# A four-layer network in one kernel: the last 512 tokens of its second feed-forward computed with every expert

## The chip, the cores and the metric

The kernel runs on one core of a Trainium2 chip. The metric is device time in microseconds, the median over runs; smaller is better. PE is the matrix engine, DVE the vector engine, ACT the scalar engine, POOL the GpSimd engine, SP the engine that only issues transfers.

## The reference

A batch of 4 sequences of 1024 tokens of 128 features passes four residual layers, `x = x + layer(layernorm(x))`: a gated scan, a feed-forward with 8 experts of which each token takes one, an attention, and a feed-forward with 16 experts of which each token takes four. What is touched is the last one, and the placing of some steps in the attention:

```python
def _L1_attn_ref(q, wq, wk, wv, wo):                 # per sequence
    Q, K, V = q @ wq.T, q @ wk.T, q @ wv.T
    attn = softmax(Q @ K.T / SCALE)                  # 1024 x 1024 scores
    out = transpose(attn @ V, (0, 2, 1)).reshape(B, S, D)
    return out @ wo.T

def _L1_ffn_ref(hidden_states, router_w, router_b, w1, b1, w2, b2):   # E = 16, K = 4
    probs = softmax(hidden_states @ router_w + router_b)
    topw, topi = top_k(probs, K)
    c = combine matrix: for each token its 4 weights, divided by their sum, 0 for the other 12 experts
    for each expert e:
        hmid = gelu(x @ w1[e] + b1[e])               # 128 -> 256
        acc = acc + (hmid @ w2[e] + b2[e]) * c[:, e] # 256 -> 128
```

## The kernel before

A tile is 128 tokens; a sequence (a "batch" b, 0 to 3) is 8 tiles. Every engine has its own program, written in order by hand, and waits on semaphores that the others raise; nothing is reordered. Products are made in three float16 passes (high times high, high times low, low times high), which `product` (L1442 to L1446) issues.

**The second feed-forward** sorts the tokens by expert, batch by batch. `dispatch(b)` (L609) on POOL issues 32 indirect transfers, one for each of 8 tiles and 4 choices, which write normalised rows to `xs_scratch` in the chip's memory at sorted places (line L618). A sorted batch has 32 x 128 rows and at most 15 padding tiles, so 47 tiles, taken as 12 quads of 4 tiles; four batches make 48 quads. For each quad SP transposes the rows in (`rows_in`, L500), PE multiplies with the weights of each tile's expert, whose number it reads from a table (`hidden1` L1594 and `output1` L1613), ACT takes the GELU twice (to float32 L781, to float16 L783), DVE subtracts the two (L1392) and adds the halves of the output (L1401), and SP stores the quad in `ys_scratch` (L506). `collect(b)` (L621) on POOL waits until all quads of the batch are stored and issues 32 indirect transfers that bring each token's four output rows back (L629, to `stage_a` for batches 0 and 2, to `stage_b` for 1 and 3). POOL's program at the end is dispatch 0 to 3 and then collect 0 to 3. `combine(b, t)` (L1403) on DVE adds the four rows of tile t with their weights to `x` (L1408, four linked instructions); it waits for the gathers of a pair of tiles. Where a combine stands in DVE's program is fixed: tile t of batch b after quad `COMBINE_AT[b] + t`, with `COMBINE_AT = (23, 33, 42)`, and what is left after the last quad. SP writes results out at the end (L512).

**The attention** runs batch by batch: `queries_keys`, then `scores_and_values` on PE with `maxima` on DVE (a row maximum L1227, a diagonal matrix of it L1234), then `shifted_scores` on PE with `probabilities` on ACT, DVE and POOL. Between these steps the output of the first feed-forward is gathered and added to `x` (`weighted_sum`, L1176), its statistics taken, and the next blocks of 512 tokens normalised (L653), turned by PE (`turned_block`) and split (L721 on ACT, L1170 on DVE). A block is half a batch; blocks 4 to 7 belong to batches 2 and 3. POOL subtracts the low half of the second feed-forward's first weights in one instruction (L602) and fetches rows of the first feed-forward meanwhile.

## Time and profile before

| | |
|---|---|
| median of 3 runs | 760.97 us (755.95, 760.97, 761.57) |
| the profiled execution's own time | 756.19 us |
| its span, first to last instruction | 754.4 us |
| PE busy | 498.5 us (66%) |
| DVE busy | 507.5 us (67%) |
| ACT busy | 399.4 us (53%) |
| POOL busy | 378.8 us (50%) |
| mean granted PE clock | 0.853 |

The profile names, for each instruction, its start, its duration and, where its engine stood idle before it, what ended the idle time. `stage_b<-ys_scratch,pos` reads: written stage_b, read ys_scratch at the places in pos. `xT_hi`, `s_hi` and the like are the rows that dispatch sends; buffer numbers are left out.

### The profile page before, as it was taken

The numbers are of one execution on the slowest core, as the hardware profiler recorded it, in microseconds if no ns is written. First come the engines' busy times: TensorE is split into PE (matmuls) and PEld (weight loads), VectorE is DVE, ScalarE is ACT, GpSimd is POOL, SyncE is SP. The second block draws the span as 40 slices with busy tenths as digits, with TensorE's granted clock in tenths as the row PEclk, the third lists the DMA queues.
The fourth block names the chain that finished last, engine by engine and source line by source line (L and its number), as shares of the span: only waits on it lengthen the run. The fifth ranks groups of instructions, "written<-read, shape, count | busy, mean of one in ns | idle before, by whom it ended". The sixth has DMA issues, their size and how long they took to land. (4 is left out here: it accounts for less than half of the span.)

```text
span 754.4 us, 16189 instructions
## 1 busy us (share of the span) xinstructions
PE 498.5 (66%) x5469; PEld 394.8 (52%) x5480; DVE 507.5 (67%) x1342; ACT 399.4 (53%) x767; POOL 378.8 (50%) x371
## 2 busy tenths in 40 slices
PE   2463640899985681976969856678989687988100
PEld 1231640789873230733737546567888576877100
DVE  4589984467796677776798865767655457676422
ACT  3574640356556481576575754487667455566000
POOL 4000047500700388122047577775887777777774
PEclk9987555899999696998999978799999899899655
DMA  8993003722312003110001133157889669988321
GB/s 238 405 419 135 1 25 110 258 70 80 110 54 84 0 22 108 40 56 2 2 22 50 43 74 77 52 154 145 176 181 159 148 150 169 179 181 186 104 65 51
DMA packets 122908, 86.51 MB, mean 115 GB/s; under 512 B 60401, under 2 KB 110273, under 8 KB 122833
## 3 DMA queue, kind: packets, MB, share of 16 engines
q1 hardware_dynamic: 112592, 64.49, 31.3%
q0 software_dynamic: 10240, 20.99, 11.6%
q8 instruction: 50, 0.82, 0.4%
q14 instruction: 26, 0.21, 0.1%
HBM read 26.72 MB, written 46.14 MB: 97 GB/s over the span
## 5 line engine op out<-in xcount | busy, mean ns | idle before, releaser
L1626 PE MATMUL ps<-w_parts,h_parts 128*128 x384 | 84.1, 284 | 32.8 <-DVE h_parts L1392 25.2
L1392 DVE TENSOR_TENSOR h_parts<-h,h_parts 128x512 f16<-128x512 f32 x96 | 66.2, 690 | 53.7 <-ACT h_parts L783 53.0
L1444 PE MATMUL ps<-wB,w_hi 128*128 128x128 f16 x384 | 87.0, 227 | 11.2 <-issue 5.6
L781 ACT ACTIVATE h<-ps 128x512 f32<-128x512 f32 x96 | 57.7, 601 | 57.4 <-PE ps L1611 54.3
L1611 PE MATMUL ps<-sel,c_rows 128*128 128x128 f16 x384 | 86.5, 225 | 0.0
L1445 PE MATMUL ps<-wB,w_hi 128*128 128x128 f16 x384 | 86.3, 225 | 0.0
L1446 PE MATMUL ps<-wB,w_lo 128*128 128x128 f16 x384 | 86.2, 225 | 0.0
L1627 PE MATMUL ps<-w_parts,h_parts 128*128 x384 | 77.1, 226 | 0.0
L629 POOL DMA_INDIRECT stage_a<-ys_scratch,pos x64 | 66.0, 1031 | 19.5 <-issue 19.5
L629 POOL DMA_INDIRECT stage_b<-ys_scratch,pos x64 | 64.0, 1001 | 20.4 <-issue 20.4
L574 POOL DMA_INDIRECT xs_scratch<-h,pos x16 | 17.0, 1063 | 99.0 <-DVE pos L1103 94.5
L1626 PEld LDWEIGHTS ps<-w_parts,h_parts 128*128 128x128 f16 x384 | 38.6, 101 | 43.4 <-issue 36.1
L618 POOL DMA_INDIRECT xs_scratch<-s_hi,pos x32 | 33.6, 1049 | 48.3 <-DVE pos L1312 38.8
L783 ACT ACTIVATE h_parts<-ps 128x512 f16<-128x512 f32 x96 | 57.2, 596 | 0.0
L1715 PE MATMUL ps<-v_hi,stage_b 128*128 128x130 f16 x256 | 48.4, 229 | 7.5 <-DVE h_parts L1340 7.5
L773 ACT COPY ysb<-ps 128x256 f32<-128x256 f32 x96 | 36.7, 382 | 29.6 <-PE ps L1628 27.2
L1163 DVE SCALAR_TENSOR_TENSOR s_lo<-ps,s_hi 128x512 f16<-128x512 f32 x48 | 32.5, 688 | 29.4 <-ACT s_hi L737 29.4
L737 ACT ACTIVATE s_hi<-ps 128x512 f16<-128x512 f32 x48 | 28.3, 594 | 41.6 <-PE ps L1541 41.3
L618 POOL DMA_INDIRECT xs_scratch<-xT_lo,pos x32 | 41.3, 1291 | 15.7 <-issue 9.5
L1716 PE MATMUL ps<-v_lo,stage_b 128*128 128x130 f16 x256 | 48.4, 227 | 0.0
L1717 PE MATMUL ps<-v_hi,h_parts 128*128 128x130 f16 x256 | 48.2, 227 | 0.0
L1444 PEld LDWEIGHTS ps<-wB,w_hi 128*128 x384 | 38.6, 100 | 16.5 <-issue 13.6
(288 smaller groups left out, 1936.8 us busy)
## 6 DMA issues: line engine op xcount, KB each, us to landing
xs_scratch<-ysb SPq DMA_DIRECT2D x30, 512.0 KB, 11.9
ys_scratch<-ysb SPq DMA_DIRECT2D x60, 256.0 KB, 2.4
xs_t<-xs_scratch SPq DMA_DIRECT2D x12, 256.0 KB, 3.1
x<-in_L_attn_x_dram SPq DMA_DIRECT2D x4, 512.0 KB, 6.1
stage_a<-in_L_ffn_W_dram SPq DMA_DIRECT2D x1, 2048.0 KB, 8.6
stage_b<-in_L_ffn_W_dram SPq DMA_DIRECT2D x1, 2048.0 KB, 14.5
stage_a<-in_L_ffn_w_dram SPq DMA_DIRECT2D x1, 2048.0 KB, 10.8
stage_b<-in_L_ffn_w_dram SPq DMA_DIRECT2D x1, 2048.0 KB, 16.4
```

Source lines behind the costliest of these rows:

```text
L618: nc.gpsimd.indirect_dma_start(xs1_dram[b], bass.IndirectOffsetOnAxis(pos1[:, b, t * K1 + k:t * K1 + k + 1], 0), xn16[b][:, t, :], None).t ...
L629: nc.gpsimd.indirect_dma_start(yg1[b % 2][:, t, k, :], None, ys1_dram[b], bass.IndirectOffsetOnAxis(pos1[:, b, t * K1 + k:t * K1 + k + 1], ...
L781: nc.scalar.activation(h32[:, buf, :], ps[:, 2 + buf, :], ACT.Gelu, scale=1.0 / WS)
L783: nc.scalar.activation(h_hi[:, buf, :], ps[:, 2 + buf, :], ACT.Gelu, scale=1.0 / WS).then_inc(gelu1, 1)
L1392: TT(h_lo[:, buf, :], h32[:, buf, :], h_hi[:, buf, :], ALU.subtract).then_inc(lo1, 1)
L1444: mm(out, a[0], b[0], start=True, stop=False)
L1445: mm(out, a[0], b[1], start=False, stop=False)
L1446: return mm(out, a[1], b[0], start=False, stop=last)
L1611: ins = mm(o, c1_rows[:, c * P:(c + 1) * P], one_expert(q * TB + t), start=False, stop=True)
L1626: mm(o, h_hi[:, buf, cols], both, start=c == 0, stop=False)
L1627: mm(o[:, 0:P], h_lo[:, buf, cols], both[:, 0:P], start=False, stop=False)
L1715: mm(o, ph, v_hi[:, kt, :], start=kt == 0, stop=False)
```

## The change

1. The last batch sorts and dispatches only its first 4 tiles of 8 (`JU = (8, 8, 8, 4)`). It needs 8 quads instead of 12, so there are 44 quads instead of 48; its dispatch and its collect issue 16 transfers each instead of 32.
2. The other 512 tokens, already turned for the router, are split into high and low halves (one ACT copy after quad 5, one DVE subtraction after quad 7). After quad 43 a loop over the 16 experts computes their hidden values 512 tokens wide with a bias column in the GELU (ACT), the output for four tiles (PE), and adds it to `x` with the column `comb` of that expert (`dense_sum`, DVE). `comb` is made by `dense_gates` after quad 10. One small transfer at the start loads the bias columns.
3. `COMBINE_AT` becomes (18, 28, 39). What combines are left after quad 43 stand in the dense loop: batch 2's tiles 5, 6, 7 at experts 1, 2, 3, and batch 3's four tiles at experts 8, 10, 12, 14.
4. In the attention, `weighted_sum(2)` moves from the end of `probabilities(0)` into `maxima(1)`; the scaling, normalising, turning and splitting of blocks 4 to 7 move later, and the copy of the second weights moves behind the normalising of blocks 2 and 3.
5. The zeroing of `xs_scratch` is two transfers of 512 KB shorter.

```diff
-    Q1 = B * QB
+    JH = TB
+    JU = (JT, JT, JT, JT - JH)
+    QU = [-(-(tiles * K1 + E1 - 1) // TB) for tiles in JU]
+    Q1 = sum(QU)
+    assert QU[0] == QB and QU[1] == QB and QU[2] == QB and JH * P == TB * P
     XS1 = 4
     AT_ONCE = 4
-    COMBINE_AT = (23, 33, 42)
+    DENSE_COMBINE = 8
+    COMBINE_AT = (18, 28, 39)
 
...
-                    pool.wait_ge(zinit1, 16 * B * (SB // JT))
-                for t in range(JT):
+                    pool.wait_ge(zinit1, 16 * (Q1 * TB // JT))
+                for t in range(JU[b]):
                     for k in range(K1):
...
-                        if u in (8, 9):
-                            block_normals(u - 2, 5)
-                        if u in (12, 14):
-                            highs(u // 2)
+                        if u in (10, 11):
+                            highs(u - 6)
+                        if u in (12, 13):
+                            block_normals(u - 6, 5)
+                        if u in (15, 16):
+                            highs(u - 9)
                     if u - 2 in values_at:
                         hc = values_at.index(u - 2)
...
-                    if b == 1:
-                        if qt in (3, 4):
-                            block_normals(qt + 1, 4)
-                        if qt == 6:
-                            highs(4)
+                    if b == 1 and qt == 5:
+                        batch_deviations(2, 3)
                 if b == 1:
-                    highs(5)
+                    block_normals(4, 4)
+                    block_normals(5, 4)
...
-            nc.scalar.copy(w2_hi, raw_w2).then_inc(ew_hi, 1)
             block_normals(2, 3)
             block_normals(3, 3)
+            nc.scalar.copy(w2_hi, raw_w2).then_inc(ew_hi, 1)
...
+                if q == 5:
+                    act.wait_ge(r_t32, 2 * B)
+                    nc.scalar.copy(xd_hi, xT32[:, 1, :]).then_inc(xd_hi_done, 1)
...
-            for pr in range(2):
-                low_sums(Q1 - 1, pr)
+            for n in range(2 * Q1, 2 * Q1 + E1 * NI1):
+                buf, e, c = n % 4, (n - 2 * Q1) // NI1, n % NI1
+                bias = b1_cols[:, e, c:c + 1]
+                act.wait_ge(h1_mm, n + 1)
+                act.wait_ge(lo1, n - 3)
+                nc.scalar.activation(h32[:, buf, :], ps[:, 2 + buf, :], ACT.Gelu, scale=1.0 / WS, bias=bias)
+                if e < 2:
+                    act.wait_ge(y1_mm, n - 3)
+                else:
+                    act.wait_ge(yd_mm, e - 1)
+                nc.scalar.activation(h_hi[:, buf, :], ps[:, 2 + buf, :], ACT.Gelu, scale=1.0 / WS, bias=bias).then_inc(gelu1, 1)
+                if e == 0:
+                    low_sums(Q1 - 1, c)
 
...
-                    if b == 1 and qt == 1:
+                    if b == 1 and qt == 3:
+                        weighted_sum(2)
+                    if b == 1 and qt == 7:
...
+            def dense_sum(e):
+
+                dve.wait_ge(yd_mm, e + 1)
+                if e > 0:
+                    dve.wait_ge(yd_done, e)
+                for t in range(JH):
+                    xt = x[:, NT - JH + t, :]
+                    ins = STT(out=xt, in0=ps[:, 6 + e % 2, t * P:(t + 1) * P], scalar=comb[:, t, e:e + 1], in1=xt, op0=ALU.mult,
+                              op1=ALU.add)
+                ins.then_inc(yd_done, 1)
...
+            dve.wait_ge(r_comb, 1)
+            for n in range(2 * Q1, 2 * Q1 + E1 * NI1):
+                buf, e, c = n % 4, (n - 2 * Q1) // NI1, n % NI1
+                dve.wait_ge(gelu1, n + 1)
+                if e < 2:
+                    dve.wait_ge(y1_mm, n - 3)
+                else:
+                    dve.wait_ge(yd_mm, e - 1)
+                TT(h_lo[:, buf, :], h32[:, buf, :], h_hi[:, buf, :], ALU.subtract).then_inc(lo1, 1)
+                if e == 0:
+                    output1(Q1 - 1, c)
+                    continue
+                if c == 0:
+                    dense_sum(e - 1)
+                    t = Q1 + e - 1 - COMBINE_AT[B - 2]
+                    if t < JT:
+                        combine(B - 2, t)
+                    if e >= DENSE_COMBINE and (e - DENSE_COMBINE) % 2 == 0 and (e - DENSE_COMBINE) // 2 < JU[B - 1]:
+                        combine(B - 1, (e - DENSE_COMBINE) // 2)
+            dense_sum(E1 - 1)
 
 
...
-                    if b == 1 and u in (11, 13):
-                        turned_block(u // 2 + 1)
+                    if b == 1 and u in (9, 10, 14, 15):
+                        turned_block(u - 5 if u < 12 else u - 8)
...
-            scores_and_values(0, values=False, turned={1: 2, 3: 3})
+            scores_and_values(0, values=False, turned={4: 2, 6: 3})
...
-                scores_and_values(b, turned={5: 4, 7: 5} if b == 1 else {})
+                scores_and_values(b)
...
+            def dense_hidden(e, c):
+
+                n = 2 * Q1 + e * NI1 + c
+                pe.wait_ge(gelu1, n - 3)
+                w = slice((e * NI1 + c) * P, (e * NI1 + c + 1) * P)
+                product(ps[:, 2 + n % 4, :], (w1_hi[:, w], w1_lo[:, w]), (xd_hi, xd_lo)).then_inc(h1_mm, 1)
+
+            def dense_output(e):
+
+                pe.wait_ge(lo1, 2 * Q1 + NI1 * (e + 1))
+                if e >= 2:
+                    pe.wait_ge(yd_done, e - 1)
+                else:
+                    pe.wait_ge(y1_cp, 2 * Q1)
+                for t in range(JH):
+                    o = ps[:, 6 + e % 2, t * P:(t + 1) * P]
+                    for c in range(NI1):
+                        buf, k = (2 * Q1 + e * NI1 + c) % 4, e * NI1 + c
+                        cols = slice(t * P, (t + 1) * P)
+                        mm(o, h_hi[:, buf, cols], w2_hi[:, k], start=c == 0, stop=False)
+                        mm(o, h_hi[:, buf, cols], w2_lo[:, k], start=False, stop=False)
+                        mm(o, h_lo[:, buf, cols], w2_hi[:, k], start=False, stop=False)
+                    ins = mm(o, selc[:, e:e + 1].to_broadcast([P, P]), c2_rows[:], start=False, stop=True)
+                ins.then_inc(yd_mm, 1)
+
+            pe.wait_ge(xd_lo_done, 1)
+            for e in range(E1 + 1):
+                for c in range(NI1):
+                    if e < E1:
+                        dense_hidden(e, c)
+                    if e == 0:
+                        output1(Q1 - 1, c, (Q1 - 1) % 2, before[2 * c:2 * c + 2])
+                if e > 0:
+                    dense_output(e - 1)
 
 
```

POOL's program at its end, where the second feed-forward begins (`s_hi`, `s_lo`, `xT_hi`, `xT_lo` hold the rows of batches 0 to 3). Before:

```order
L618 DMA xs_scratch<-s_hi,pos 6144x256 x32
L618 DMA xs_scratch<-s_lo,pos 6144x256 x32
L618 DMA xs_scratch<-xT_hi,pos 6144x256 x32
L618 DMA xs_scratch<-xT_lo,pos 6144x256 x32
L629 DMA stage_a<-ys_scratch,pos 128x128 x32
L629 DMA stage_b<-ys_scratch,pos 128x128 x32
L629 DMA stage_b<-ys_scratch,pos 128x128 x32
```

In the change:

```order
L635 DMA xs_scratch<-s_hi,pos 6144x256 x32
L635 DMA xs_scratch<-s_lo,pos 6144x256 x32
L635 DMA xs_scratch<-xT_hi,pos 6144x256 x32
L635 DMA xs_scratch<-xT_lo,pos 4096x256 x16
L646 DMA stage_a<-ys_scratch,pos 128x128 x32
L646 DMA stage_b<-ys_scratch,pos 128x128 x32
L646 DMA stage_b<-ys_scratch,pos 128x128 x16
```

The fourth and the last step of the queue are halved; nothing else of it moved.

DVE's program after the last quad's subtractions. Before:

```order
L1392 TENSOR_TENSOR h_parts<-h,h_parts 128x512
L1401 TENSOR_TENSOR ysb<-ps,ysb 128x256
L1408 SCALAR_TENSOR_TENSOR x<-stage_a,gate,x 128x128 x4
L1401 TENSOR_TENSOR ysb<-ps,ysb 128x256 x2
L1408 SCALAR_TENSOR_TENSOR x<-stage_a,gate,x 128x128 x8
L1408 SCALAR_TENSOR_TENSOR x<-stage_b,gate,x 128x128 x32
```

In the change, from the combine after quad 43 through experts 0 to 2 (L1493 is the subtraction of high from full hidden values, L1460 `dense_sum`, L1447 a combine):

```order
L1447 SCALAR_TENSOR_TENSOR x<-stage_a,gate,x 128x128 x4
L1493 TENSOR_TENSOR h_parts<-h,h_parts 128x512
L1440 TENSOR_TENSOR ysb<-ps,ysb 128x256
L1493 TENSOR_TENSOR h_parts<-h,h_parts 128x512
L1440 TENSOR_TENSOR ysb<-ps,ysb 128x256
L1493 TENSOR_TENSOR h_parts<-h,h_parts 128x512
L1460 SCALAR_TENSOR_TENSOR x<-ps,comb,x 128x128 x4
L1447 SCALAR_TENSOR_TENSOR x<-stage_a,gate,x 128x128 x4
L1493 TENSOR_TENSOR h_parts<-h,h_parts 128x512 x2
L1460 SCALAR_TENSOR_TENSOR x<-ps,comb,x 128x128 x4
L1447 SCALAR_TENSOR_TENSOR x<-stage_a,gate,x 128x128 x4
```

The sum of expert e-1 and a combine, where there is one, stand between the two subtractions of expert e.

DVE's program at the passage from batch 0's probabilities to batch 1's maxima. Before:

```order
L1337 CAST stage_b<-wB 128x512
L1176 SCALAR_TENSOR_TENSOR x<-h,gate,x 128x128 x8
L973 BN_STATS st<-x 128x6 x8
L976 BN_AGGR mv<-st 128x2 x8
L1214 SCALAR_TENSOR_TENSOR qk_room<-ps,qk_room 128x512 x4
L1227 TENSOR_REDUCE nmax<-ps 128x1
L1231 RECIPROCAL osum<-ps 128x1
L1234 TENSOR_SCALAR wD<-ident,nmax 128x128
```

In the change (the reduction, the reciprocal and the diagonal come four times ahead of L1206; the last two of those twelve rows are shown):

```order
L1377 CAST stage_b<-wB 128x512
L1244 SCALAR_TENSOR_TENSOR qk_room<-ps,qk_room 128x512 x4
L1257 TENSOR_REDUCE nmax<-ps 128x1
L1261 RECIPROCAL osum<-ps 128x1
L1264 TENSOR_SCALAR wD<-ident,nmax 128x128
```

```order
L1261 RECIPROCAL osum<-ps 128x1
L1264 TENSOR_SCALAR wD<-ident,nmax 128x128
L1206 SCALAR_TENSOR_TENSOR x<-h,gate,x 128x128 x8
L1002 BN_STATS st<-x 128x6 x8
L1005 BN_AGGR mv<-st 128x2 x8
```

The weighted sum and its statistics now follow the split of the queries and keys instead of standing ahead of it.

## Rows read from the trace of the kernel before

**Rows 1.** Chain of work that ended last, in order (start us, us, what).

```profile
705.94 1.22 issue
746.56 2.46 DMA stage_b<-ys_scratch,pos
```

**Rows 2.** Timeline of POOL (start us, us, engine, line, what, count, idle before).

```profile
526.81 0.97 POOL L618 DMA_INDIRECT xs_scratch<-xT_lo,pos  x1 [6.22 <-DVE pos L1312]
550.82 0.97 POOL L618 DMA_INDIRECT xs_scratch<-xT_lo,pos  x1 [0.30 <-issue]
577.90 1.50 POOL L629 DMA_INDIRECT stage_a<-ys_scratch,pos  x1 [0.30 <-issue]
663.64 0.95 POOL L629 DMA_INDIRECT stage_a<-ys_scratch,pos  x1 [0.30 <-issue]
```

**Rows 3.** Busy time of each engine in a stretch without DVE waits.

```profile
655.90:694.00 38.10, 33.70 (x487) 30.36 (x488) 29.12 (x71) 25.28 (x57) 29.42 (x29) 1.00 0.89 192
```

**Rows 4.** Timeline of DVE: combines of batch 0, tiles 0, 3, 4, 6.

```profile
589.78 1.58 DVE L1408 SCALAR_TENSOR_TENSOR x<-stage_a,gate,x 128x128 f32<-128x128 f32 x4 [5.92 <-DMA stage_a<-ys_scratch,pos]
604.48 1.53 DVE L1408 SCALAR_TENSOR_TENSOR x<-stage_a,gate,x 128x128 f32<-128x128 f32 x4
612.24 1.51 DVE L1408 SCALAR_TENSOR_TENSOR x<-stage_a,gate,x 128x128 f32<-128x128 f32 x4 [4.36 <-DMA stage_a<-ys_scratch,pos]
622.77 1.51 DVE L1408 SCALAR_TENSOR_TENSOR x<-stage_a,gate,x 128x128 f32<-128x128 f32 x4 [2.81 <-DMA stage_a<-ys_scratch,pos]
```

**Rows 5.** Timeline of SP, a store; then the page's issues, us to landing.

```profile
607.90 0.36 SPq L506 DMA_DIRECT2D ys_scratch<-ysb  x1
...
ys_scratch<-ysb SPq DMA_DIRECT2D x60, 256.0 KB, 2.4
```

**Rows 6.** Timeline of PE: 512 columns, 128 columns, a wait for DVE.

```profile
263.58 0.38 PE L1444 MATMUL ps<-qk_room 128*128 128x512 f16 x1
263.80 0.38 PE L1445 MATMUL ps<-qk_room 128*128 128x512 f16 x1
...
650.93 0.22 PE L1445 MATMUL ps<-wB,w_hi 128*128 128x128 f16 x1
650.98 0.22 PE L1446 MATMUL ps<-wB,w_lo 128*128 128x128 f16 x1
...
592.11 0.39 PE L1626 MATMUL ps<-w_parts,h_parts 128*128 x1 [4.07 <-DVE h_parts L1392]
```

**Rows 7.** Timeline of DVE: linked, unlinked and PSUM-reading instructions, several stretches.

```profile
591.28 0.68 DVE L1392 TENSOR_TENSOR h_parts<-h,h_parts 128x512 f16<-128x512 f32 x1
591.88 0.41 DVE L1401 TENSOR_TENSOR ysb<-ps,ysb 128x256 f32<-128x256 f32 x1
...
636.12 1.50 DVE L1408 SCALAR_TENSOR_TENSOR x<-stage_b,gate,x 128x128 f32<-128x128 f32 x4
...
213.85 2.18 DVE L1176 SCALAR_TENSOR_TENSOR x<-h_parts,gate,x 128x128 f32<-128x128 f32 x8
...
298.63 2.48 DVE L1214 SCALAR_TENSOR_TENSOR qk_room<-ps,qk_room 128x512 f16<-128x512 f32 x4
```

**Rows 8.** Timeline of PE and DVE: from the last product to DVE's start.

```profile
304.28 0.22 PE L1717 MATMUL ps<-v_hi,h_parts 128*128 128x130 f16 x1
304.53 0.17 DVE L1231 RECIPROCAL osum<-ps 128x1 f32<-128x1 f32 x1 [0.83 <-PE ps L1717]
```

**Rows 9.** Attention: timelines of DVE and POOL, and a row of PE's waits.

```profile
248.41 3.25 DVE L1234 TENSOR_SCALAR wD<-ident,nmax 128x128 bf16<-128x128 f32 x1
287.83 8.42 DVE L1176 SCALAR_TENSOR_TENSOR x<-h,gate,x 128x128 f32<-128x128 f32 x8 [4.34 <-DMA h<-ys_scratch,pos]
...
243.62 7.95 POOL L589 TENSOR_TENSOR w_parts<-stage_b,w_parts 128x4096 f16<-128x4096 f32 x1 [34.32 <-ACT w_parts L900]
286.30 7.89 POOL L602 TENSOR_TENSOR w_lo<-stage_a,w_hi 128x4096 f16<-128x4096 f32 x1
...
PE ps L1705 <- DVE qk_room L1214: 13.8, 1, 13.8
```

More of the change, by code:

```diff
@@ L448, in _ @@
             for b in range(B):
-                for k in range(SB // JT):
+                for k in range(QU[b] * TB // JT):
                     sp.dma_start(xs1_dram[b].rearrange("(k p r) d -> k p (r d)", p=P, r=JT)[k], zeros16).then_inc(zinit1, 16)
@@ L623, in collect @@
                 for par in range(2):
-                    pool.wait_ge(y_st1[par], 16 * (QB // 2) * (b + 1))
+                    pool.wait_ge(y_st1[par], 16 * (sum(QU[:b + 1]) // 2))
                 if b >= 2:
                     pool.wait_ge(yadd1, JT * (b - 1))
-                for t in range(JT):
+                for t in range(JU[b]):
                     for k in range(K1):
@@ L1429, in _ @@
                         combine(b, q - COMBINE_AT[b])
-            for pr in range(2):
-                output1(Q1 - 1, pr)
-            for t in range(max(0, Q1 - COMBINE_AT[B - 2]), JT):
-                combine(B - 2, t)
-            for t in range(JT):
-                combine(B - 1, t)
+            dve.wait_ge(r_comb, 1)
[18 more added lines that the diff above has]
+            dense_sum(E1 - 1)
         @block.tensor
@@ L1666, in token_ranks @@
                        sel_bf[:, t:t + 1, :].to_broadcast([P, rest, E1]), start=False, stop=t == JT - 2)
-                for t in range(JT):
-                    ins = mm(ps[:, bank, JT * E1:JT * E1 + E1], ones_bf[:], sel_bf[:, t, :], start=t == 0, stop=t == JT - 1)
+                for t in range(JU[b]):
+                    ins = mm(ps[:, bank, JT * E1:JT * E1 + E1], ones_bf[:], sel_bf[:, t, :], start=t == 0, stop=t == JU[b] - 1)
                 ins.then_inc(r_cnt, 1)
@@ L1757, in shifted_scores @@
                         if b < ALONE:
-                            pe.wait_ge(lo_made, 4 + 2 * b if not previous else 5 + hc)
+                            pe.wait_ge(lo_made, 4)
                         if b >= ALONE:
@@ L1797, in _ @@
                     token_ranks(B - 1, 1)
-            for pr in range(2):
-                output1(Q1 - 1, pr, 1, before[2 * pr:2 * pr + 2])
+            def dense_hidden(e, c):
[28 more added lines that the diff above has]
+                    dense_output(e - 1)
 _INS = ["L0_attn_x", "L0_attn_W", "L0_ffn_Wr", "L0_ffn_br", "L0_ffn_ln_g", "L0_ffn_ln_b", "L0_ffn_W1", "L0_ffn_b1",
```

71 lines of the change are left out of this document (46 added, 25 removed).

## The prediction

> **What bounds the kernel now.** I read the chain of waits first. It ends in POOL's gathers of the last batch: POOL stands still for 1.22 us before them, until PE's last quad is stored, and from the last gather at 746.56 to its landing there are 2.46 us more [rows 1]. Read back on POOL's own timeline, nothing else interrupts it after 526.81: 32 scatters of batch 3 last until 577.90 (51.1 us; the first 16 of them end at 550.82, so 24.0 us), and then two collects take 85.7 us together, 42.9 us each [rows 2]. So two chains bound the second feed-forward together: POOL's list of transfers, and the quads of PE, ACT and DVE, which POOL waits for once. The reader sees the tie in the third view, DVE's timeline: the combines of batch 0 wait for gathers on every second tile (5.92 us before the first, 4.36 and 2.81 us before tiles 4 and 6 [rows 4]), and as they stand in the quads' order, those waits hold the quads up. Where no combine waits PE is busy 33.7 of 38.1 us at a granted clock of 1.00 [rows 3].
>
> **POOL.** 32 of its 256 transfers go. The dispatch of batch 3 ends 27.1 us earlier (577.90 less 550.82), the last collect is some 20 us shorter. That is 47 us off one of the two chains. It is a gain only as far as the quads follow, and three combines are placed 5, 5 and 3 quads earlier to let them.
>
> **The attention part.** Before, DVE waits 4.34 us for the gather of batch 2, and its weighted sum then takes 8.42 us instead of 2.18, because it stands still until POOL's long subtraction ends (286.30 plus 7.89 is 294.19); the split of queries and keys comes at 298.63, and PE waits 13.8 us for it [rows 7, 9]. The change puts that split first. But the wait mostly finds another holder: after the first row maximum comes the diagonal (L1234), and such an instruction too stood still under POOL's other long subtraction, which ended at 251.57 (it took 3.25 us instead of 0.3, from 248.41) [rows 9]. So DVE gets past it at 294.2 in either kernel. From there 7 more row maxima at 1.5 to 1.8 us, the weighted sum with statistics (4.5 us) and the scales (1.1 us) end near 311 where they ended at 316 before; then ACT's normalising of two blocks (3.2 us), which was spread between tiles before, stands alone ahead of the attention output. I take 2.7 us of gain there, and give 1.2 back for two splits that move into batch 1's probabilities, where ACT has little idle time: 1.5 us of gain. Bounds: the whole 13.8 us less the 1.2 given back, or a loss of 3 us if the moved blocks come late for batch 2's queries. The copy of the second weights starts 3.2 us later; POOL's subtraction of them ends then at 255, before ACT's first exponential at 261, so it costs nothing.
>
> **The quads up to number 43.** Two instructions of some 0.7 us join DVE's program ahead of batch 3's places, so batch 3's dispatch starts 0.7 us later and its collects at 550.8 - 1.5 + 0.7 = 550.0 (call it A). The gathers of a pair of tiles land 11.9, then 34.3 (tile 4) and 44.9 us (tile 6) after a collect's start [rows 2, 4]. Batch 1's collect waits for quad 23, in which the combine of tile 5 stands now: A + 34.3 + 3.3 for the tile after tile 4, + 3.4 until its quad is stored (604.48 to 607.90) + about 1 for the table load there, + 2.4 to land [rows 4, 5] = 594.4. Batch 2's collect waits for quad 35, in which batch 1's tile 7 stands: 594.4 + 44.9 + 3.3 + 3.9 + 2.4 = 649. Its predecessor has been issued at 594.4 + 42.9 = 637, so **POOL now stands idle for 12 us that it did not before**; of the 27 us it is ahead, 15 are left (it started this collect at 663.64 [rows 2]). Quad 43 holds batch 2's tile 4, whose gather lands at 649 + 34.3 = 683.3. In the kernel before, quad 43 had its GELU at 677 to 680. So the end of quad 43 does not come earlier at all: 27 us of POOL time are spent in waiting for quads that wait for combines.
>
> **The dense loop.** By work alone an expert costs PE 6 products of 512 columns at 0.22 us and 28 of 128 at 0.055 us [rows 6], 2.9 us. But DVE's order closes a ring: the sum of expert e-1 waits for its output, the second subtraction of expert e stands behind that sum, and the output of e waits for the subtraction. Once round: 0.25 us from the last product to DVE's start [rows 8]; four instructions of 128 columns at 0.26 us, 1.05 us (eight unlinked ones take 2.18 us [rows 7]); the subtraction until PE starts, 591.28 to 592.11, 0.83 us [rows 6, 7]; 27 steps of 0.0555 us, 1.5 us. That is 3.65 us, of which only 1.3 us hides the next expert's hidden products. A combine in the ring adds 1.42 us more (1.50 less the overlap [rows 7]), at seven experts. ACT needs 2.1 us an expert and hides.
>
> The new sum reads PSUM, and the 0.26 us is from rows that read SBUF. At 512 columns PSUM readers follow each other every 0.60 us ((2.48 - 0.69) / 3) and so does the SBUF reader (591.28 to 591.88) [rows 7], so I take no surcharge; bounds are 0.24 and 0.35 us an instruction, the latter if nothing overlaps. The Trainium skill's page "VectorE: DVE Perf Modes", in its section on the TRN2 errata, charges a PSUM source 62 cycles at 0.96 GHz more than an SBUF source, 65 ns. By that estimate the loop would be 16 x 4 x 0.065 = 4.2 us longer and the forecast 4 us higher; the rows of this trace at 512 columns don't show it.
>
> **The sum** against the profiled execution. The combine in quad 43 ends for DVE at 683.3 + 1.4 = 684.7; two subtractions and two additions of halves are done 2.0 us later, PE's first dense output ends at 686.7 + 0.15 + 1.5 = 688.3. Fifteen rounds: 15 x 3.65 = 54.8; seven combines: 9.9; last sum 1.4; store to landing 2.4. 756.8. The ring leaves PE gaps of 0.8 to 2.3 us, and the seven-us stretches at half clock elsewhere followed gaps of 3 to 4 us (after the wait of 4.07 us [rows 6]); I add 2 us for one such stretch somewhere in what is new. 759 against a span of 754.4, 4.6 us longer; own time 761 against 756.19, 0.6%. The runs' median of 760.97 is 4.8 us above the profiled execution; with the same ratio the forecast is 765. The gathers of batch 3 (start at 692, landed at 704 and 714) are early for experts 8 to 14; the small transfer of biases, the shorter zeroing and the gates after quad 10 lie beside waits and cost nothing (PE needs the small inputs only after 80 us). Were the biases not hidden there, they would cost a few us once.
>
> **Rivals.**
> - *The ring does not close* (0.07): an expert costs PE's 2.9 us. 15 x 0.75 + 9.9 = 21 less: 744. Against it: DVE executes in order, and the sum and the subtraction stand as listed.
> - *The attention gives what PE waited* (0.14): DVE's diagonal is not held up, everything behind comes some 10 to 12 us earlier. For it: PE's wait of 13.8 us is real. Against it: the 3.25 us row. 753 to 755.
> - *PE's clock falls in the dense loop* (0.18), the rival on the slow side beyond my own: at half clock output takes 3.0 us, hidden products 2.6 us, which then no longer fit the 2.13 us of DVE work; a round without combine becomes 5.6 us and one with 6.6 us. All 15 rounds: +26 us, half of them +13: 778 to 791. It decides once gaps of PE as in the combine rounds (2.3 us) suffice; for it, PE's share there sinks to 55%; against it, waits of 1.1 to 2.5 us between quads have left the clock alone.
> - *The collects wait less than I find* (0.06), a gain: quads 24 to 43 run at 3.5 us and pair the gathers off earlier. At most the 12 us of POOL's new idle time: 753.
> - *Transfers land later* (0.05): collects now run beside quads at full rate, where the scatters took 1.6 us each instead of 1.3; 10% on three collects, +12 us: 777.
> - My own case, 0.50: 757 to 772.
>
> **How the numbers follow.** A measurement of this kernel tells about 1% (7.6 us) from no change. Faster by more than 1%: 0.07, half of 0.20 for the two cases that end at the bound, 0.04 from my own case's edge: 0.21. Slower by more: 0.18 + 0.05 and 0.09 of my own case: 0.32. Within: 0.47. The range for 8 in 10 reaches from 748, below which only the open ring and a full attention gain lie, to 783, with half the dense rounds at low clock inside.
>
> **What would show it.** POOL: the first collect at 550, the third at 649 after some 12 us of idle. DVE: combines waiting on gathers in quads 20 to 43 as before. The dense loop: outputs of two experts 3.65 us apart, 5.1 with a combine, PE waiting in each for DVE's subtraction. Attention: batch 1's row maxima held until 294 by POOL, exponentials of batch 1 2 to 3 us earlier than 319. The forecast is wrong if the third collect starts at 637 (quads were not tied), if rounds last 2.9 us (no ring) or more than 5 us without a combine (clock), or if everything after 320 is shifted by ten.

## The result and the profile of the changed kernel

The changed kernel takes 771.55 us (770.12 to 772.56, 4 runs) against 758.49 us of the kernel before (755.95 to 761.57): 1.0186 times as long, 95% interval 1.0150 to 1.0221 (the two medians alone give 1.017). It is slower, by 1.9% where 0.5% was forecast. The time lies in the stated range, at the upper end of the case I held likeliest (757 to 772). Its profiled execution has a span of 770.8 us (754.4 before; 759 forecast). First its busy times and the chain that ended last, by engine and by line, from its page:

```profile
PE 542.2 (70%) x5801; PEld 421.0 (55%) x5812; DVE 536.0 (70%) x1410; ACT 428.7 (56%) x808; POOL 341.7 (44%) x339
...
PE 4%; DVE 4%; issue 1%; DMA 0%; POOL 0%; ACT 0%; DVEq 0%
DVE x L1460 2%; PE ps L1886 1%; DVE h_parts L1493 1%; PE ps L1887 1%; PE ps L1888 1%; DVE x L1447 1%; PE ps L1889 1%; DMA stage_a<-ys_scratch,pos 0%; POOL stage_a L646 0%; PE ps L1513 0%; PE ps L1514 0%; PE ps L1515 0%; DVE ysb L1440 0%; ACT h_parts L964 0%; DVEq L74 0%
```

PE works 44 us more, POOL 37 us less. The end no longer hangs on POOL's gathers [rows 1] but on PE and DVE in turn: L1460 is the dense sum, L1493 the subtraction, L1886 to L1889 the dense output. That is the ring of the forecast. DVE's timeline of it (start us, us, engine, line, what, count, idle before), two rounds without a combine and one with:

```profile
722.42 1.13 DVE L1460 SCALAR_TENSOR_TENSOR x<-ps,comb,x 128x128 f32<-128x128 f32 x4 [1.06 <-PE ps L1889]
723.46 0.68 DVE L1493 TENSOR_TENSOR h_parts<-h,h_parts 128x512 f16<-128x512 f32 x1
724.37 0.69 DVE L1493 TENSOR_TENSOR h_parts<-h,h_parts 128x512 f16<-128x512 f32 x1 [0.22 <-ACT h_parts L964]
725.98 1.13 DVE L1460 SCALAR_TENSOR_TENSOR x<-ps,comb,x 128x128 f32<-128x128 f32 x4 [0.92 <-PE ps L1889]
...
733.10 1.13 DVE L1460 SCALAR_TENSOR_TENSOR x<-ps,comb,x 128x128 f32<-128x128 f32 x4 [0.92 <-PE ps L1889]
734.14 1.51 DVE L1447 SCALAR_TENSOR_TENSOR x<-stage_b,gate,x 128x128 f32<-128x128 f32 x4
735.56 1.29 DVE L1493 TENSOR_TENSOR h_parts<-h,h_parts 128x512 f16<-128x512 f32 x2
738.08 1.13 DVE L1460 SCALAR_TENSOR_TENSOR x<-ps,comb,x 128x128 f32<-128x128 f32 x4 [1.23 <-PE ps L1889]
```

A round takes 3.56 us (725.98 less 722.42; 3.65 forecast), one with a combine 4.98 (5.07 forecast). Fifteen rounds lie between the first sum at 702.91 and the last at 767.25: 64.3 us, where 64.7 was worked out. The dense loop is as forecast. What is late is its start. POOL's timeline at the beginning of the last dispatch and of the first three collects shows where:

```profile
533.72 0.97 POOL L635 DMA_INDIRECT xs_scratch<-xT_lo,pos  x1 [6.23 <-DVE pos L1344]
...
556.75 0.98 POOL L646 DMA_INDIRECT stage_a<-ys_scratch,pos  x1 [0.30 <-issue]
...
606.62 0.95 POOL L646 DMA_INDIRECT stage_b<-ys_scratch,pos  x1 [7.23 <-DMA ys_scratch<-ysb]
...
662.65 0.95 POOL L646 DMA_INDIRECT stage_a<-ys_scratch,pos  x1 [13.80 <-issue]
```

| point | forecast | measured | late by |
|---|---|---|---|
| first collect starts | 550.0 | 556.75 | 6.8 |
| second | 594.4 | 606.62 | 12.2 |
| third | 649 | 662.65 | 13.7 |
| tile 4 of batch 2 combined | 683.3 | 696.19 | 12.9 |
| first dense sum | 688.6 | 702.91 | 14.3 |
| end, without the 2 us allowed for the clock | 756.8 | 770.8 | 14.0 |

So there are two steps to explain: 6.8 us ahead of the first collect (the attention and, as is found below, chance), and 5.4 us between the first and the second. Of the latter, tile 4's gathers landed 37.2 us after the collect's start, 34.3 before (2.9 us). The mean share of the DMA engines was 0.98 in that stretch and 0.76 before; that this is the reason is not shown. PE, which had stood still for the gathers, went on at half clock. DVE's wait, and then PE's timeline, which stands in quad 22 and resumes in 23:

```profile
593.93 1.51 DVE L1447 SCALAR_TENSOR_TENSOR x<-stage_a,gate,x 128x128 f32<-128x128 f32 x4 [6.88 <-DMA stage_a<-ys_scratch,pos]
```

```profile
596.19 0.39 PE L1695 MATMUL ps<-w_parts,h_parts 128*128 x1 [4.27 <-DVE h_parts L1431]
...
597.66 0.31 PE L1513 MATMUL ps<-wB,w_hi 128*128 128x128 f16 x1
597.76 0.31 PE L1514 MATMUL ps<-wB,w_hi 128*128 128x128 f16 x1
```

Products of 128 columns follow each other every 0.107 us there instead of 0.055, with a granted clock of 0.50 from 596 to 600, which is 1.2 GHz: from tile 5's combine (597.23) to the collect 9.4 us passed, where I had reckoned 6.8.

Two smaller steps follow: 1.5 us more at the third collect, and 1.4 us between tile 4's combine and the first dense sum. In the latter PE stood for 4.87 us and made the first dense output at half clock (granted 0.50 from 698 to 702). From this row to the sum at 702.91 it took 3.2 us, where 1.5 and 0.25 had been reckoned:

```profile
699.73 0.27 PE L1886 MATMUL ps<-w_parts,h_parts 128*128 128x128 f16 x1 [4.87 <-DVE ysb L1440]
```

In the attention POOL's long subtractions held DVE's diagonal twice, for 6.90 and 6.80 us (before, the first held a diagonal for 3.25 us and the second the weighted sum, which took 8.42 us [rows 9]). Timelines of DVE and POOL:

```profile
250.86 6.90 DVE L1264 TENSOR_SCALAR wD<-ident,nmax 128x128 bf16<-128x128 f32 x1
...
290.68 6.80 DVE L1264 TENSOR_SCALAR wD<-ident,nmax 128x128 bf16<-128x128 f32 x1
```

```profile
249.73 7.94 POOL L606 TENSOR_TENSOR w_parts<-stage_b,w_parts 128x4096 f16<-128x4096 f32 x1 [38.75 <-ACT w_parts L919]
...
289.46 7.92 POOL L619 TENSOR_TENSOR w_lo<-stage_a,w_hi 128x4096 f16<-128x4096 f32 x1
```

### The profile page after: what moved, and what is told of

It reads as the page before. It is cut to its first block and busy times, and to the rows that moved or that the text cites. A ratio compares the mean times of both kernels' runs of the same rounds, so it can differ in the third digit from the quotient of the medians.

```text
span 770.8 us, 16884 instructions
## 1 busy us (share of the span) xinstructions
PE 542.2 (70%) x5801; PEld 421.0 (55%) x5812; DVE 536.0 (70%) x1410; ACT 428.7 (56%) x808; POOL 341.7 (44%) x339
## 5 line engine op out<-in xcount | busy, mean ns | idle before, releaser
L1695 PE MATMUL ps<-w_parts,h_parts 128*128 x352 | 75.6, 280 | 30.8 <-DVE h_parts L1431 24.3
L1513 PE MATMUL ps<-wB,w_hi 128*128 128x128 f16 x368 | 84.1, 229 | 10.0 <-issue 5.6
L1431 DVE TENSOR_TENSOR h_parts<-h,h_parts 128x512 f16<-128x512 f32 x88 | 60.6, 688 | 40.4 <-ACT h_parts L800 40.2
L1514 PE MATMUL ps<-wB,w_hi 128*128 128x128 f16 x368 | 83.5, 227 | 0.0
L798 ACT ACTIVATE h<-ps 128x512 f32<-128x512 f32 x88 | 52.9, 601 | 52.9 <-PE ps L1680 51.6
L1680 PE MATMUL ps<-sel,c_rows 128*128 128x128 f16 x352 | 79.0, 224 | 0.0
L1696 PE MATMUL ps<-w_parts,h_parts 128*128 x352 | 69.6, 223 | 0.0
L646 POOL DMA_INDIRECT stage_b<-ys_scratch,pos x48 | 49.0, 1022 | 21.6 <-issue 14.4
L1695 PEld LDWEIGHTS ps<-w_parts,h_parts 128*128 128x128 f16 x352 | 34.9, 99 | 41.5 <-issue 35.1
L1193 DVE SCALAR_TENSOR_TENSOR s_lo<-ps,s_hi 128x512 f16<-128x512 f32 x48 | 32.5, 688 | 31.3 <-ACT s_hi L754 30.4
L800 ACT ACTIVATE h_parts<-ps 128x512 f16<-128x512 f32 x88 | 52.5, 596 | 0.0
L790 ACT COPY ysb<-ps 128x256 f32<-128x256 f32 x88 | 33.7, 382 | 25.3 <-PE ps L1697 24.6
L1513 PEld LDWEIGHTS ps<-wB,w_hi 128*128 x368 | 37.5, 102 | 14.1 <-issue 11.5
L1610 PE MATMUL ps<-wC,b_rows 128*128 128x128 f16 x192 | 43.5, 227 | 0.0
```

Source lines behind the costliest of these rows:

```text
L646: nc.gpsimd.indirect_dma_start(yg1[b % 2][:, t, k, :], None, ys1_dram[b], bass.IndirectOffsetOnAxis(pos1[:, b, t * K1 + k:t * K1 + k + 1], ...
L798: nc.scalar.activation(h32[:, buf, :], ps[:, 2 + buf, :], ACT.Gelu, scale=1.0 / WS)
L800: nc.scalar.activation(h_hi[:, buf, :], ps[:, 2 + buf, :], ACT.Gelu, scale=1.0 / WS).then_inc(gelu1, 1)
L1431: TT(h_lo[:, buf, :], h32[:, buf, :], h_hi[:, buf, :], ALU.subtract).then_inc(lo1, 1)
L1513: mm(out, a[0], b[0], start=True, stop=False)
L1514: mm(out, a[0], b[1], start=False, stop=False)
```

## The experiments

In each, ratios are to the kernel before on the same chip, with 95% intervals. "dispatch(0)" is POOL's first transfer of the second feed-forward, the point up to which the attention counts (386.50 before, 393.19 in the change).

### The two parts apart

**Dense part alone** (all attention lines as before).

> The changed kernel with the attention as it was before (blocks 4 to 7 turned and split where they were, weighted sum of batch 2 ahead of batch 1's split, copy of the second weights first); everything of the dense part stays. Theory A, the attention part costs what the two traces show at the first dispatch of the second feed-forward (386.50 before, 393.19 in the change, 6.7 us) and all behind it is shifted by that: dispatch(0) at 386 to 387, own span 764, median 765, ratio to before 1.008. Theory B, the 1.75 us that the change's first feed-forward loses at 141 to 147 belong to the dense part or to chance, and only 5 us to the attention: dispatch(0) at 388, median 766.5, ratio 1.011. Theory C, the shift is made up by POOL's 7.2 and 13.8 us of waiting for quads, so the attention costs nothing at the end: median 771, ratio 1.017.

Measured: 769.91 us, 1.0194 (1.0112 to 1.0276); dispatch(0) at 390.26. The loss is nearly whole without the attention part, so it sits in the dense part. Theory A's ratio (1.008) lies below the interval, B's (1.011) just below it and C's (1.017) inside; the four runs reach from 765.87 to 774.69. 3.8 us at dispatch(0) were left without an edit to explain them.

**Attention part alone** (the kernel before with only those lines changed).

> The kernel before with the attention part of the change alone; sorted quads, combines and collects as before. Theory A, the moved steps cost 5 to 6.9 us and POOL's chain at the end passes them on whole: dispatch(0) at 391.4 to 393.2, median 764 to 765.5, ratio 1.007 to 1.009. Theory B, they cost it at the first dispatch but waits behind absorb it: dispatch(0) as in A, median 758 to 760. Theory C, as I forecast, the attention gains 1.5 us and the 6.9 us come from elsewhere: dispatch(0) at 385 to 387, median 757. In A, DVE's diagonal of batch 0 stands still for about 6.9 us until POOL's first long subtraction ends, that of batch 1 for 6.8 us.

Measured: 760.06 us, 1.0050 (1.0022 to 1.0078); dispatch(0) at 392.69. Theory C falls: the part brings no gain. The median fits theory B. dispatch(0) came 6.2 us later than in the first profile of before; by the ratio the whole kernel is 3.8 us longer (1.7 to 5.9 by its interval).

**The kernel before, once more.**

> The kernel before, unchanged, profiled a second time, to see how far its stages move from one execution to the next. Theory A, the stages repeat: dispatch(0) at 386 to 387, collect(0) at 577 to 579, and the 3.8 us by which dispatch(0) came later in the run with the dense part alone (390.26, with the attention program of before) belong to the dense part's edits. Theory B, PE's half-clock stretches and the landing of transfers differ between executions of one program: dispatch(0) anywhere from 386 to 390, span 752 to 760, and those 3.8 us are no effect of an edit. Ratio 1.000 within 0.004 in both.

Measured: 756.58 us, 1.0009 (0.9983 to 1.0035), span 753.0, with dispatch(0) at 389.84. Theory B: one program moves by 3.3 us up to there from one execution to the next. POOL's first scatter of batch 0 in it:

```profile
389.84 1.05 POOL L618 DMA_INDIRECT xs_scratch<-s_hi,pos  x1 [38.99 <-DVE pos L1312]
```

The profile of before that I had read was thus an early one there. Over all profiles with the old attention dispatch(0) lies at 386.50, 388.76, 389.84, 390.26 and 391.56, mean 389.4; with the changed one, and no further edit of it, at 391.89, 392.36, 392.69, 392.69, 393.19 and 393.98, mean 392.8. The attention part costs 3.4 us at that point. Of the five, the two profiles without the dense part have a mean of 388.2 and the three with it 390.2; each group is spread by about 3 us, so a cost of up to 2 us from the dense part there is neither shown nor excluded.

Against the forecast the change is 8.2 us late at dispatch(0) (393.19 for 385.0): 1.5 us are the gain that did not come, 3.4 the loss, and 3.3 chance, since the profile I had read was 2.9 us earlier than the mean and that of the change 0.4 later. 1.4 of the 8.2 us are back by the first collect (the last 16 scatters took 23.0 us instead of 24.0, which is 1.0 of them), and that leaves the 6.8 of the table.

### Where the attention's gain went

The attention run and this second profile of before can be held against each other. ScalarE's cast of batch 0's attention output, and its first copy of batch 2's queries; first before, then the attention part alone:

```profile
319.88 1.06 ACT L808 CAST ysb<-xn 128x1024 f16<-128x1024 f32 x1
...
351.78 0.60 ACT L793 ACTIVATE qk_room<-ps 128x512 f16<-128x512 f32 x1 [3.80 <-PE ps L1446]
```

```profile
317.10 1.03 ACT L808 CAST ysb<-xn 128x1024 f16<-128x1024 f32 x1
...
354.57 0.60 ACT L793 ACTIVATE qk_room<-ps 128x512 f16<-128x512 f32 x1 [2.93 <-PE ps L1445]
```

The change is 2.8 us ahead at the first and 2.8 us behind at the second. The 2.8 us ahead hang on the execution: against the first profile of before (cast at 316.72) it is 0.4 us behind. Counted from the start of POOL's second long subtraction, the cast comes after 30.4 and 30.8 us in the two profiles of before, after 27.1 us here and 27.9 in the change, so 2.5 to 3.7 us are gained, where 2.7 was forecast. What is given back does not hang on the execution: from the cast to the queries' copy it takes 31.9 us in both profiles of before, 37.5 here and 37.7 in the change. That is 5.6 us where I had put 1.2. Three runs looked at the pieces.

**PE's gap filled:**

```diff
+                    if u == 1 and b == 1:
+                        for i in range(20):
+                            mm(ps[:, 2, :], ones_bf[:], dg[:, 0:TB, :].rearrange("p t q -> p (t q)"), start=True, stop=True)
                     if u == 1 and previous:
                         projected(b - 1)
```

> The changed kernel with 20 products of 512 columns more, whose result nobody reads, in the 4.7 us in which PE waits for the attention output of batch 0 (315.05 to 319.75). Theory A, PE's clock falls because of that gap: with it filled the 24 products behind it follow each other every 0.055 us instead of 0.107, the exponential of the fourth tile of batch 1 comes 2 to 2.5 us earlier than 324.24, dispatch(0) 1.5 to 2.5 us earlier than 393.2. Theory B, the clock is lost elsewhere: spacing stays 0.107, nothing gained, or the added work itself delays by up to 1 us.

Measured: 764.46 us (2 runs), 1.0123 (1.0053 to 1.0193); dispatch(0) at 389.10. PE's timeline at the output's products and the exponential of the fourth tile on ACT, in the change:

```profile
319.75 0.29 PE L1513 MATMUL ps<-pw_hi,ysb 128*128 128x128 f16 x1 [4.70 <-DVE ysb L1276]
...
320.04 0.31 PE L1513 MATMUL ps<-pw_hi,ysb 128*128 128x128 f16 x1
320.15 0.31 PE L1514 MATMUL ps<-pw_lo,ysb 128*128 128x128 f16 x1
...
324.24 0.69 ACT L833 ACTIVATE wB<-ps,pbias_c 128x512 f32<-128x512 f32 x1 [2.72 <-PE ps L1818]
```

and with the gap filled:

```profile
318.51 0.22 PE L1513 MATMUL ps<-pw_hi,ysb 128*128 128x128 f16 x1
318.56 0.22 PE L1514 MATMUL ps<-pw_lo,ysb 128*128 128x128 f16 x1
...
320.74 0.69 ACT L833 ACTIVATE wB<-ps,pbias_c 128x512 f32<-128x512 f32 x1 [0.64 <-PE ps L1818]
```

The spacing is 0.107 us behind the gap and 0.055 with it filled, and ACT waits 0.64 instead of 2.72 us for PE: 2.1 us of the 5.6 are the clock (1.4 of the 3.5 us by which that row is earlier were there before the gap), and 1.7 of them are left at the queries' copy. In both profiles of the kernel before PE waits only 1.00 us at this place, and its spacing there is 0.055. Theory A.

Where the rest arises can be read from ACT's timeline between the cast and the queries' copy. ACT stands idle there for 12.1 us in the attention part alone and for 7.5 us in the kernel before, and the two splits that moved there add 1.1 us of work: 5.6 us in all. The idle time at the fourth tile and the one behind it is 2.4 us longer (the clock), the last wait 0.9 us shorter, and 3.0 us come in the middle. There PE stands at the turn of block 4 for the split of batch 1's values on DVE (L1399, a wait that the turn did not have in the kernel before), and ACT waits for the products behind the turn. In the change:

```profile
338.42 1.09 PE L1522 MATMUL ps<-ident,xh 128*128 128x128 f32 x4 [6.39 <-DVE v_lo L1399]
...
341.25 0.69 ACT L833 ACTIVATE wB<-ps,pbias_c 128x512 f32<-128x512 f32 x1 [3.27 <-PE ps L1818]
```

In the attention part alone the two waits are 6.40 and 3.27 us; in both profiles of before no turn there waits longer than 1.26 us. No run removed this wait alone, so its 3.0 us are read from the trace and not tested.

**POOL's second subtraction cut to 8 columns:**

> The changed kernel with POOL's long subtraction of the low first weights (7.9 us at 289.46) cut to its first 8 columns, so the low weights are left out of the computation; everything else stays. Theory A, that subtraction holds DVE's diagonal of batch 1 (6.8 us for 0.3): the diagonal takes 0.3, the cast of the attention output starts 5 to 6.5 us earlier than 318.46, dispatch(0) at 386 to 388 instead of 393.19, median 766. Theory B, PE's values and ACT's normalising bound that stretch too: the diagonal takes 0.3, but the cast comes only 1 to 3 us earlier, dispatch(0) at 390 to 392, median 769.

Measured: 768.77 us, 1.0192 (1.0135 to 1.0250); diagonal 0.27 us instead of 6.80, ScalarE's cast at 311.00 instead of 317.40, dispatch(0) at 386.70. Of these 6.4 us 1.7 were there before the edit could act, as the subtraction itself starts earlier than in the change (289.46):

```profile
287.76 0.21 POOL L619 TENSOR_TENSOR w_lo<-stage_a,w_hi 128x8 f16<-128x8 f32 x1
```

So the lock costs 4.7 us at the cast, a little less than theory A's 5 to 6.5 and more than B's 1 to 3, and 4.8 us at dispatch(0). The kernel of this run leaves out the low halves of the other 4088 columns. Its profiled execution has a span of 762.8 us, 8 less than the change, but the four runs reach from 764.57 to 771.63 and the median is only 2.8 us below that of the change. What the attention gives is not passed on whole.

**The copy of the second weights first again:**

```diff
+            nc.scalar.copy(w2_hi, raw_w2).then_inc(ew_hi, 1)
             block_normals(2, 3)
             block_normals(3, 3)
-            nc.scalar.copy(w2_hi, raw_w2).then_inc(ew_hi, 1)
```

> The changed kernel with ScalarE's copy of the second weights back ahead of the normalising of blocks 2 and 3; the rest of the attention part stays. Theory A, the later copy makes POOL's first long subtraction start late (249.73, 243.62 before) and DVE's diagonal of batch 0 stand still for 6.9 us instead of 3.25: the subtraction starts at 245 to 247, ends 3 us earlier, and so do the exponentials of batch 0; dispatch(0) 2 to 3.5 us earlier than 393.2, near 390. Theory B, that lock is hidden, what counts is the clock of PE: exponentials of batch 0 and dispatch(0) as in the change within 1 us.

Measured: 769.62 us (2 runs), 1.0191 (1.0117 to 1.0264); POOL's subtraction at 244.81, DVE's diagonal held until 252.8 instead of 257.8, first exponential 263.70 instead of 265.73, dispatch(0) at 389.97. The lock itself is no shorter (6.73 us); it lies earlier, and 2.0 of the 5 us are left at the exponentials. dispatch(0) fits theory A, but its 3.2 us are no more than one program moves by. The time is that of the change within its noise.

### The dense loop's ring

```diff
-                if c == 0:
+                if c == 1:
                     dense_sum(e - 1)
```

(and the combines with it, behind the second subtraction).

> The changed kernel with the sum of expert e-1 and the combine behind the second subtraction of expert e instead of between the two; nothing else. Theory A, the rounds of 3.55 us (4.98 with a combine) come from DVE's order: PE no longer waits for the second subtraction, rounds without a combine become PE's 2.9 to 3.0 us, those with one DVE's 3.7 us; 8 x 0.6 + 7 x 1.3 is 14 us: dense loop 50 us instead of 64.3, median 757, ratio to before 0.999. Theory B, PE's or ACT's own work sets the rounds: 770 to 772. Theory C, the closer rounds make PE's clock or the transfers worse and only half comes: 764.

Measured: 749.18 us (10 runs), 0.9893 (0.9859 to 0.9927): 22 us less than the change with one condition moved, and faster than the kernel before. The sums now run from 699.50 to 746.31, 46.8 us instead of 64.3, which is 17.5 us. PE's waits (us, times, longest) in the loop, in the change and here:

```profile
PE ps L1886 <- DVE h_parts L1493: 18.1, 14, 2.0
```

```profile
PE ps L1886 <- DVE h_parts L1493: 2.9, 4, 1.3
```

The mechanism is shown. I had expected 14 us; a round behind one with a combine takes only 2.24 us, since PE is by then ahead. Of the rest of the 22 us 3.4 are an earlier start of the loop in this execution, ahead of all that the edit touches; they are not the edit's.

### The places of the combines

**The places of before:**

```diff
-    COMBINE_AT = (18, 28, 39)
+    COMBINE_AT = (23, 33, 42)
```

> The changed kernel with COMBINE_AT (23, 33, 42), the places of before, and nothing else. Theory A, the earlier places are the harmful sub-step, since they put combines 4 and 5 of batch 0 into quads 22 and 23 and combine 7 of batch 1 into quad 35, which the next collects wait for: with the old places quad 23 holds tile 0 and quad 35 tile 2, whose gathers have long landed, so collect(1) starts at 599 to 601 (606.62), collect(2) at 648 to 652 (662.65), the dense sums begin at 680 to 685 (702.91) and the loop, with ten combines in the closed ring, takes 68.6 us: median 751 to 757, ratio 0.997. Theory B, the places do not matter, quads are bound by transfers and PE: collect(2) at 658 or later, median 770 or more.

Measured: 757.10 us (10 runs), 1.0011 (0.9982 to 1.0039). Theory A, in the two collects, the first sum and (within 0.1 us) the median. Those three numbers are worth 14.5 us by the medians and 13 by the ratios. POOL starts its second and third collect 6.5 and 11.9 us earlier, although dispatch(0) lies at 392.69, within 0.5 us of the change:

```profile
600.10 0.95 POOL L646 DMA_INDIRECT stage_b<-ys_scratch,pos  x1 [1.29 <-DMA ys_scratch<-ysb]
...
650.76 0.96 POOL L646 DMA_INDIRECT stage_a<-ys_scratch,pos  x1 [7.71 <-issue]
```

The first dense sum comes at 679.49, 23.4 us earlier than 702.91, and no combine in a quad waits for a gather; the loop takes 73.4 us, since ten combines in the closed ring cost 1.43 us each and PE's clock fell in it a few times. So with its old places and a closed ring the dense part costs nothing and brings nothing.

**No combine ahead of the quad that a collect waits for:**

```diff
-    DENSE_COMBINE = 8
-    COMBINE_AT = (18, 28, 39)
+    DENSE_COMBINE = 9
+    COMBINE_AT = (24, 36, 44)
```

> The changed kernel with COMBINE_AT (24, 36, 44) for (18, 28, 39): no combine of a batch stands in a quad that POOL's next collect waits for; all eight of batch 2 at experts 1 to 8 and the four of batch 3 at experts 9, 11, 13, 15. Theory A, the collects start late because quads 23 and 35 hold combines that wait for gathers: collect(1) starts straight behind collect(0) at 599.5 (606.6 in the change), collect(2) at 641 to 645 (662.65), POOL idles less than 3 us in all, quad 43 ends by 675 and the dense loop takes 15 x 3.55 + 12 x 1.43, 70 us: median 745 to 752, ratio 0.985. Theory B, the quads are held by PE, DVE and the landing of gathers anyway and end when they did: collect(2) at 655 or later, five more combines in the closed ring: 775 to 779.

(SP's two transfers of batch 1's result move behind the last quad with its combines.)

Measured: 760.67 us, 1.0043 (1.0016 to 1.0070): 10.9 us less than the change, 9 to 16 short of theory A. The second collect starts at 602.73 and the third at 652.05, after 7.04 us of idling: that quads 24 to 35 hold no late gather did not bring them to 641. They take 4.1 us each beside the collect; PE is busy 16.3 of 20 us between 620 and 640, the DMA share is 0.93, and in the list of waits PE stands for the rows of the quads (`wA<-xs_scratch`, `wB<-xs_scratch`) only 3.3 us in 55. What sets those 4.1 us stays open. From the first sum (680.73) the loop takes 75.1 us with its twelve combines.

### Versions that beat both kernels

**Late combines, open ring, attention of before:**

> The changed kernel with three edits at once: the attention as it was before, the sum of expert e-1 behind the second subtraction of expert e, and COMBINE_AT (24, 36, 44). Theory A, the three costs are separate and add: the dense sums begin at 675 to 678 (680.7 in the run with late combines alone, less 3 to 6 for the attention), the loop is bound by DVE's own work, 16 x 2.25 + 12 x 1.42 = 53 us, so the last sum lies at 730 and the median is 735 to 738, ratio to before 0.973. Theory B, the attention's shift does not reach the end: 739 to 741. Theory C, the earlier loop outruns the gathers of batches 2 and 3 and waits for them: 748 or more.

Measured: 732.28 us (4 runs), 0.9713 (0.9648 to 0.9777), 39 us below the change (36 by the ratios) and 22 below the kernel before. Theory A, with a median 2.7 us below its 735. The sums begin at 677.22 and end at 727.19, 50.0 us. DVE's timeline shows it at work without a pause in these rows, at 3.66 us a round with a combine and 2.24 without:

```profile
706.69 1.12 DVE L1463 SCALAR_TENSOR_TENSOR x<-ps,comb,x 128x128 f32<-128x128 f32 x4
707.72 1.51 DVE L1450 SCALAR_TENSOR_TENSOR x<-stage_b,gate,x 128x128 f32<-128x128 f32 x4
709.14 1.29 DVE L1496 TENSOR_TENSOR h_parts<-h,h_parts 128x512 f16<-128x512 f32 x2
710.35 1.12 DVE L1463 SCALAR_TENSOR_TENSOR x<-ps,comb,x 128x128 f32<-128x128 f32 x4
711.38 1.28 DVE L1496 TENSOR_TENSOR h_parts<-h,h_parts 128x512 f16<-128x512 f32 x2
712.59 1.12 DVE L1463 SCALAR_TENSOR_TENSOR x<-ps,comb,x 128x128 f32<-128x128 f32 x4
```

**The same with the changed attention:**

> The kernel with late combines and open ring (732.3 us with the attention of before), now with the attention part of the change. It prices that part where the end hangs on the chain of quads. Theory A, the 4 to 6 us at dispatch(0) reach the end whole: dispatch(0) at 392 to 394, median 736 to 738. Theory B, waits behind absorb them, as they did in the run of the attention part alone (0.5%, 3.8 us at most): median 732 to 734.

Measured: 733.31 us, 0.9707 (0.9664 to 0.9749); dispatch(0) at 392.36. One microsecond apart from the run above: theory B. The attention part's 3.4 us are nearly absorbed behind it.

**Three combines of batch 2 in quads 41 to 43** (`COMBINE_AT = (24, 36, 41)`, attention of before):

> The kernel with late combines, open ring and the attention of before (732.3 us), with COMBINE_AT (24, 36, 41) for (24, 36, 44): tiles 0, 1 and 2 of batch 2 in quads 41, 42, 43, nine combines in the dense loop instead of twelve. Theory A, the loop is bound by DVE's own work, 16 x 2.25 + 9 x 1.42 = 48.8 us instead of 53, and the gathers of tiles 0 to 2 (landed 12 and 23 us after 648) make no quad wait: 3 to 4 us less, median 728 to 729.5. Theory B, the combines only move: the quads 41 to 43, where PE is at work for over nine tenths, get later by as much, or the loop falls on PE's 2.95 us a round: 731 to 733.

Measured: 732.05 us (6 runs), 0.9702 (0.9663 to 0.9740). Same as with none of them there: theory B. The first dense sum came at 679.12 for 677.22, and the loop took 48.0 us for 50.0.

## Why the prediction was off

The mechanism of the dense loop and the wait of the collects were found, and the sign of the excess was right (a forecast of 0.5% slower against 1.9%), but the sum was 12 us short in the profiled execution: 6.8 us up to the first collect, 5.4 to the second, 1.5 to the third and 1.4 at the first dense output, less 0.8 and 0.3 in between and at the end, and less the 2 allowed for the clock.

- **The dense ring: right.** 3.56 and 4.98 us a round for 3.65 and 5.07, 64.3 us for 64.7. The sum that reads PSUM took 1.04 us for its four instructions (722.42 to 723.46), 0.26 each, as from SBUF rows. The 4 us that the Trainium skill's page "VectorE: DVE Perf Modes" would have added by its section on the TRN2 errata do not appear; here the rows decide. The open ring, to which I gave 0.07 as something that might happen of itself, was right as an edit.
- **POOL waits for quads that wait for combines: right in kind, too small in size.** I had 12 us of idling ahead of the third collect (13.8 measured), and had found that quad 43 would end no earlier. The term that failed is the second collect, "A + 34.3 + 3.3 + 3.4 + about 1 + 2.4": 49.9 us came instead of 44.4, since the gathers landed 2.9 us later and PE passed quad 23 at half clock. I had listed both as rivals, one for all transfers (0.05) and one for the dense loop (0.18), but in neither place where they occurred. The clock fell where DVE's wait for a gather left PE standing for 4.3 us; it was half at the first dense output too, behind 4.87 us (1.4 us), and in the dense loop, with gaps of 1 to 2 us, it fell once in the change and cost about 1 us. The last two use up the 2 us allowed.
- **What I did not draw from it:** I took the three numbers of COMBINE_AT as a help that stays without effect. The run with the old places shows that they were the loss (757.10 for 771.55 us). My own working had the number for it: a quad that holds tile 5 is stored 34.3 + 3.3 + 3.4 us after the collect's start, one that holds tile 0 as soon as it is computed. I never worked out the sum for the places of before.
- **The attention: wrong in sign.** Forecast 1.5 us of gain, measured 3.4 us of loss (means of eleven profiles). The stretch up to the attention output was about as forecast (2.7; 2.5 to 3.7 measured). The lock behind it was right in kind, but DVE got past it at 297.4 and not at 294.2, as POOL's subtraction started later; cutting it gave 4.7 us. The step that failed is "I give 1.2 back for two splits that move into batch 1's probabilities": the splits do cost 1.1 us, but 5.6 were given back. Put at nothing were the clock (2.4 us, of which the filled gap gave back 2.1), since the work moved there left PE standing for 4.70 us, and PE's new wait at the turn of block 4 (3.0 us); another wait became 0.9 us shorter. The step on the copy of the second weights was wrong too: I had POOL's subtraction end at 255, ahead of the first exponential, and forgot that DVE's diagonals stand ahead of it; it held one until 257.8.
- **Chance:** 3.3 us of the lateness at dispatch(0) come from single profiles: I had read one of the kernel before that was 2.9 us earlier than the mean there, and that of the change was 0.4 us later. My 5 us between the profiled execution and the median of 760.97 was of the same kind: more runs give 755 to 758 for the kernel before.

## What to carry to other kernels

When an in-order engine consumes data that another queue produces, and that queue waits in turn for the engine's later output, moving the consumer earlier can make both late, as it did here: put consumers behind the unit that the producer waits for, and work out the sum for the old places as well. In a loop over engines, look at what stands between two instructions that another engine waits for; an instruction that can stand behind both costs less there, and here moving it shortened the loop by 17.5 us. And take an edit's cost from several profiles of the same program before charging 3 us to it.

## What the runs showed of the hardware

PE's clock was at half speed behind waits of 4.3, 4.7 and 4.9 us (at 596.19, 319.75 and 699.73 in the change), and twenty products that nobody reads kept it up at the second of them. The length of the wait alone does not tell it: at the same wait for a transfer in the first feed-forward, near 145, the products behind 2.43 us ran at full speed in the run of the attention part and at half speed in the run with late combines. Such places make one program differ by 3 us at dispatch(0): one execution of the kernel before waited 2.40 us near 145 and the other 3.66, and they were 1.5 us apart at the split of batch 0's queries (238.20 and 239.65). Then, behind equal waits of 2.17 us, the granted clock between 240 and 242 was 1.00 in the one and 0.50 in the other, and at the next row maximum they were 2.9 us apart (240.74 and 243.61). DVE instructions that read PSUM and those that read SBUF were equally fast at 128 columns, 0.26 us apart. And DVE's short diagonal (0.29 us) stood still under POOL's long subtraction for up to 6.9 us, until the subtraction's end, while the row maximum and the reciprocal just ahead of it, beside which the subtraction already ran, were not slowed (1.23 us from 289.29 and 0.17 from 290.59 in the change).
